# A fused vision-text layer: copies, one bank and two products moved in the latent loop, queries ahead of statistics in the mixture loop, more buffers and a folded norm in the tile loop

### What does this kernel compute?

```
h = concat(patch_embedding(x), txt)                       # 64 x 165 x 256
# latent attention, 16 heads of 16
xn = layernorm(h)
latent = (xn @ W_k + xn @ W_v) @ W_down_kv                # 64 wide
k, v = latent @ W_up_k, latent @ W_up_v
scores = q k^T / 16 * decay(|i - j|);  h = h + softmax(scores) v @ W_o
# mixture of attention heads: 8 experts of width 128, two of them for each token
s = layernorm(h);  a = layernorm(s, ln1_w, ln1_b)
y = s + sum over the 2 chosen e of gate_e * (attention(q_e, k, v, relative table) @ o_w[e] + o_b[e])
# mixture of feed-forward experts: 16 experts, two of them for each token
n = layernorm(y, ln2_w, ln2_b)
out = h + y + sum over the 2 chosen e of gate_e * (relu(n @ w1[e] + b1[e]) @ w2[e] + b2[e])
```

### What does the change do?

1. Latent loop. ScalarE, in place of VectorE, copies piece 2 (74x384) out of bank_p. The third chunk of the output projection goes to bank_p in place of bank_g; it waits for a copy out of bank_p, and turn 0 at t = 0 waits for its add. At t = 1 `latent(n + 1)` moves ahead of turn 4, at t = 2 `keys(n + 1, 2)` ahead of turn 5. The remainders' copy of the latent product (`latR`) comes ahead of the whole one.
2. Mixture loop. VectorE takes the second chunk of queries ahead of `source_variance(n + 2)`.
3. Tile loop. 16 tile buffers in place of eight, with six semaphores: load k waits until tile k - 6 is turned and the results of tile k - 16 are stored. W1 is multiplied once by the norm's weight (two ScalarE passes over 128x2048), the norm's bias goes into b1 by 32 products of one column (TensorE) and one add (VectorE); ScalarE then does one plain copy a tile in place of two products.
4. Sum. Five buffers in place of three.
5. Some semaphores of the setup and of the tail are merged.

```diff
+XS = 6
+XG = 16
+DEEP = 5
...
             def take_latent(p):
                 act.wait_ge(lat_done, at(act, p + 1))
-                nc.scalar.copy(latT[:, :], PJ[0:LAT, 0:PAIR])
-                nc.scalar.copy(latR[:, :, :].rearrange("p a (b r) -> p a b r", b=2), ends_of(PJ[0:LAT, 0:PAIR])).then_inc(lat_ready, 1)
+                nc.scalar.copy(latR[:, :, :].rearrange("p a (b r) -> p a b r", b=2), ends_of(PJ[0:LAT, 0:PAIR]))
+                nc.scalar.copy(latT[:, :], PJ[0:LAT, 0:PAIR]).then_inc(lat_ready, 1)
...
-                    if (t >= 1 and now) or (t == 0 and before_):
-                        latent_turned(n, t)
+                    turned = (t >= 1 and now) or (t == 0 and before_)
+                    if turned:
+                        latent_turned(n, t, 0)
                     if ahead:
                         if t == 1:
                             take_query(n + 1, 1 - par, 0)
                         if t == 3:
                             take_key(n + 1, 1 - par, 3)
+                    if turned:
+                        latent_turned(n, t, 2)
                     if now:
                         latent_exp(n, t, 0)
...
-            for c in range(HALF):
-                last = nc.scalar.activation(xT[:, k % 2, c, :], S_BANKS[k % 2][:, c * FT:(c + 1) * FT], ACT.Identity,
-                                            bias=lnw[:, 3, c:c + 1], scale=lnw[:, 2, c:c + 1])
-            last.then_inc(x_ready, 1)
+            nc.scalar.copy(xT[:, k % 2, :, :].rearrange("p c r -> p (c r)"), S_BANKS[k % 2][:, 0:HALF * FT]).then_inc(x_ready, 1)
...
-                    nc.vector.tensor_tensor(hb[:, par, 2, :], PJ[0:TT, 0:D], hb[:, par, 2, :], ALU.add).then_inc(h1_ready, 1)
+                    nc.vector.tensor_tensor(hb[:, par, 2, :], PT[0:TT, 0:D], hb[:, par, 2, :], ALU.add).then_inc(h1_ready, 1)
...
                     if now:
                         latent_max(n, t, 0)
-                    if turned:
-                        latent_turned(n, t, 2)
...
                     two_experts(n)
+                if ahead:
+                    take_queries(n, 1, k)
                 if ahead2:
                     source_variance(n + 2, par)
                 if ahead:
-                    take_queries(n, 1, k)
                     two_gates(n, par, k)
...
+                if i == 0 and t == 0 and (k is None or k >= 2):
+                    pe.wait_ge(h1_ready, 2 * n - 2)
...
+                    if t == 1 and ahead:
+                        latent(n + 1)
+                    if t == 2 and ahead:
+                        keys(n + 1, 2, lk_ready, n * QUADS + QUADS + 2)
                     if turned:
                         if t != 2:
                             quad_turn(n, t, 4, k)
...
-                        out_project(n - 1, False, h1_ready, 2 * n - 1)
+                        out_project(n - 1, False, lt_dve, (n * QUADS + 2) * 4 + 3 if now else n * QUADS * 4)
...
+            pe.wait_ge(place_ready, pairs)
+            for e in range(EF):
+                for c in range(HALF):
+                    last = mm(CT[:, e:e + 1], w1b[:, e, c * 128:(c + 1) * 128], lnw[:, 3, c:c + 1], start=c == 0, stop=c == 1)
+            last.then_inc(fold_done, 1)
```

More of the change, by code:

```diff
@@ L443, in early_fusion @@
         stored = sem("stored")
-        b2_in = sem("b2_in")
         map_ready = sem("map_ready")
-        pads_out = sem("pads_out")
-        x_got = [sem(f"x_got{b}") for b in range(8)]
+        tail_set = sem("tail_set")
+        fold_done = sem("fold_done")
+        w1_scaled = sem("w1_scaled")
+        x_got = [sem(f"x_got{b}") for b in range(XS)]
         x_turned = sem("x_turned")
@@ L455, in early_fusion @@
         y_out = [sem(f"y_out{b}") for b in range(4)]
-        y_got = [sem(f"y_got{b}") for b in range(3)]
+        y_got = [sem(f"y_got{b}") for b in range(DEEP)]
         summed = sem("summed")
@@ L674, in _ @@
                 sp.wait_ge(y_out[b], 16 * ((tiles - b + 3) // 4))
-            for n in range(3):
+            for n in range(DEEP):
                 load_outputs(n)
@@ L680, in _ @@
                     sp.wait_ge(finished, 16 * n)
-                sp.dma_start(rows[n * PAIR:(n + 1) * PAIR, :].rearrange("(c p) d -> p c d", p=TT), rsd[:, n % 3]).then_inc(finished, 16)
-                if n >= 1 and n + 2 < pairs:
-                    load_residual(n + 2)
-                    load_outputs(n + 2)
+                sp.dma_start(rows[n * PAIR:(n + 1) * PAIR, :].rearrange("(c p) d -> p c d", p=TT), rsd[:, n % DEEP]).then_inc(finished, 16)
+                if n >= 1 and n + DEEP - 1 < pairs:
+                    load_residual(n + DEEP - 1)
+                    load_outputs(n + DEEP - 1)
             sp.wait_ge(finished, 16 * pairs)
@@ L853, in take_values, with latent_turned @@
                 last.then_inc(lv_ready, 1)
-            def latent_turned(n, t):
-                act.wait_ge(lt_done, at(act, n * (QUADS * GROUP) + (t - 1) * GROUP + 1))
-                nc.scalar.copy(lpm[:, (t + 3) % 2 * 4, :], TURN[0][:, 0:WIDE]).then_inc(lt_act, 1)
+            def latent_turned(n, t, i):
+                act.wait_ge(lt_done, at(act, n * (QUADS * GROUP) + (t - 1) * GROUP + i + 1))
+                q = (t + 3) % 2
+                if i == 2:
+                    o, b = lpr[:, 2 * q, :], TURN[0][0:2 * REM, 0:WIDE]
+                else:
+                    o, b = lpm[:, 4 * q, :], TURN[0][:, 0:WIDE]
+                nc.scalar.copy(o, b).then_inc(lt_act, 1)
             def latent_exp(n, t, j):
@@ L1569, in _ @@
             tile_map()
+            dve.wait_ge(fold_done, 1)
+            link(nc.vector.tensor_tensor(w1b[:, :, 256], w1b[:, :, 256], CT[:, 0:EF], ALU.add))
+            linked()
+            dve.wait_ge(w1_scaled, HALF)
             held = {}
@@ L1811, in latent_pair @@
                         if t == 1:
-                            latent(n + 1)
                             keys(n + 1, 0, lat_ready, n + 2)
                         if t == 2:
-                            keys(n + 1, 2, lk_ready, n * QUADS + QUADS + 2)
                             latent_values(n + 1, n * QUADS + QUADS + 3)
```

72 lines of the change are left out of this document (38 added, 34 removed).

### Where does the old version spend its time?

How to read it: one execution, slowest core, us unless ns; L and a number is a source line. 1 busy time by engine, 2 the same in 40 slices (tenths; PEclk the granted TensorE clock), 3 DMA queues, 4 the chain that set the end, 5 groups by cost and what they waited for, 6 DMA issues and landing times.

```text
span 3458.3 us, 62176 instructions
## 1 busy us (share of the span) xinstructions
PE 2754.6 (80%) x20957; PEld 1884.8 (55%) x20957; DVE 2404.0 (70%) x6010; ACT 1648.5 (48%) x5709; POOL 762.7 (22%) x871
## 2 busy tenths in 40 slices
PE   3768888888888888858999999999999997588500
PEld 2435555555555555535666666666666665466400
DVE  3548878888878878836777777777777776555444
ACT  2336767666666666723333333333334332476400
POOL 0000000000000000012333333333333332466400
PEclk9869999999999999979999999999999998799855
DMA  7110000001000001024444445444444442455576
GB/s 195 35 31 23 27 25 25 25 27 34 27 25 25 25 26 35 18 85 131 146 151 150 148 145 153 145 150 148 137 150 151 146 145 86 137 173 171 168 232 216
DMA packets 251493, 353.57 MB, mean 102 GB/s; under 512 B 34791, under 2 KB 218258, under 8 KB 246826
## 3 DMA queue, kind: packets, MB, share of 16 engines
q1 hardware_dynamic: 220970, 289.80, 28.0%
q0 software_dynamic: 27072, 57.96, 5.4%
q10 hardware_dynamic: 3136, 1.84, 0.2%
HBM read 193.42 MB, written 160.25 MB: 102 GB/s over the span
## 4 chain that ended last, share of the span: by engine, by line
DMA 19%; PE 13%; DVE 11%; issue 6%; POOL 3%; SPq 2%; ACT 1%; DVEq 0%; POOLq 0%
PE wide L1845 7%; DMA arena<-h_rows 6%; DMA arena<-token_rows 3%; DMA expert_queries<-arena 3%; DMA token_rows<-arena 2%; DMA arena<-expert_queries,qidx 2%; POOL arena L770 2%; DMA arena<-routed_rows 2%; PE wide L1881 2%; DVE arena L1427 1%; DVE arena L1425 1%; DVE arena L1424 1%; DVE stA L1439 1%; DVE st L1475 1%; DVE resid L1484 1%
## 5 line engine op out<-in xcount | busy, mean ns | idle before, releaser
L867 ACT ACTIVATE arena<-arena 128x165 f32<-128x165 f32 x1536 | 646.0, 424 | 226.5 <-DVE arena L1232 226.5
L1226 DVE TENSOR_TENSOR arena<-wide,decay 128x990 f32<-128x990 f32 x256 | 302.5, 1182 | 182.1 <-PE wide L1696 181.1
L1845 PE MATMUL wide<-ow,arena 128*110 128x256 f32 x1536 | 350.4, 386 | 7.4 <-DVE arena L1427 6.0
L1845 PEld LDWEIGHTS wide<-ow,arena 128*110 128x110 f32 x1536 | 267.8, 178 | 78.4 <-DVE arena L1427 17.2
L720 POOL COPY arena<-arena 128x192 f32<-128x192 f32 x128 | 40.8, 348 | 1182.2 <-DVE arena L1248 1182.2
L1232 DVE TENSOR_REDUCE arena<-arena 128x6 f32<-128x990 f32 x256 | 299.9, 1172 | 0.1
L867 ACT ACTIVATION_READ_ACCUMULATOR arena<-arena 128x1 f32 x1536 | 290.7, 189 | 0.0
L1852 PE MATMUL bank_p<-qw,arena 128*110 128x512 f32 x384 | 196.9, 637 | 62.7 <-DVE arena L1326 62.7
L770 POOL DMA_INDIRECT arena<-expert_queries,qidx x192 | 201.3, 1049 | 191.4 <-DMA expert_queries<-arena 143.3
L1243 DVE COPY arena<-bank_h 128x384 f32<-128x384 f32 (+1 forms) x384 | 209.3, 545 | 1.8 <-PE bank_h L1716 0.9
L747 POOL DMA_INDIRECT routed_rows<-xnf,rows_u x192 | 192.2, 1001 | 61.9 <-issue 56.2
(11 more groups left out here) (259 smaller groups left out, 6173.8 us busy)
## 6 DMA issues: line engine op xcount, KB each, us to landing
expert_queries<-arena SPq DMA_DIRECT2D x96, 440.0 KB
masks<-onehot_rows SPq DMA_DIRECT2D x32, 1320.0 KB, 8.1
rel_span<-arena SPq DMA_DIRECT2D x64, 493.5 KB, 4.0
arena<-routed_rows SPq DMA_DIRECT2D x180, 128.5 KB, 2.3
arena<-h_rows SPq DMA_DIRECT2D x64, 330.0 KB
arena<-token_rows SPq DMA_DIRECT2D x64, 330.0 KB
h_rows<-arena SPq DMA_DIRECT2D x32, 330.0 KB
arena<-rel_span SPq DMA_DIRECT2D x128, 82.5 KB
```

The source lines that it names most:

```text
L867: last = nc.scalar.activation(row, row, ACT.Exp, bias=lmax[:, place, 3 * (j % 2) + s:3 * (j % 2) + s + 1], scale=1.0, accum_out=sums[:, s, ...
L1226: nc.vector.tensor_tensor(lsc[:, place].rearrange("p s (h k) -> p h s k", h=2), both, same, ALU.mult).then_inc(ls_taken, 1)
L1845: i = mm(ACC[j // 2][0:TT, (j % 2) * D:(j % 2 + 1) * D], lhs(j), rhs, start=seq_start and j != 1, stop=last_, skip_group_check=True)
```

### What were the times without the change?

| what | value |
|---|---|
| median of 3 runs | 3451.23 us (3448.03 to 3464.27) |
| profiled execution | 3460.05 us, span 3458.3 us |
| TensorE (PE) busy | 2754.6 us, 80% of the span |
| VectorE (DVE) busy | 2404.0 us, 70% |
| ScalarE (ACT) busy | 1648.5 us, 48% |
| GpSimd (POOL) busy | 762.7 us, 22% |

### Faster or slower?

Change in run time: -5.3%.

The median is 3271.98 us (3268.49 to 3275.63) against 3457.36 before, taken beside it: a ratio of 0.9466 (0.9443 to 0.9489), 185 us less. The forecast was 162 us less. The profiled execution's span fell from 3458.3 to 3266.7 us, 191.6, and the profile says where.

What follows compares the result with a forecast made beforehand. TensorE, with waits, led the latent loop and was 94% busy in the mixture; the tile loop waited for loads, the sum was transfers. -91 - 26 - 41 - 4 = -162 us from 3451.23 gave 3289 us, range 3230 to 3370.

Steps and rivals of the forecast that it cites:

- Chunk in bank_p: Latent loop: the second projection's wait for VectorE's first add goes whole, 1.41 us a pair.
- Copy and products: Latent loop: ScalarE's copy and earlier product and keys save 0.85 us in two quads, 0.68 in the third, each pair.
- the upper end: Latent loop: 3.25 us a pair, -101 us in all, if ScalarE is never late.
- Mixture: Mixture loop: TensorE's 1.97 us wait for queries goes, partly replaced by gathers; 0.88 us a step, -26 us (0 to -69).
- I take the held-up one: Mixture loop: assumed a held-up fifth gather, worth 0.45 us a step on that path, against about 1.45 with a free one.
- Tile loop: Loop over 180 tiles: 16 buffers remove 40.7 us of load waits, 1.36 us a tile, -41 us (-20 to -56).
- the end that I had given to a rival: Tile loop: tiles stay bound by stores landing in four result buffers, only -20 us, 3310 us total; chance 0.05.
- Sum: Last stage: five buffers in place of three save only a start, -4 us (0 to -55).
- As steady as if the engines that take part were full: Sum: transfer share 0.73 early, 0.71 late, read as full engines, so deeper buffers save only a start, -4 us.
- The sign that I had named for being right: Sum: the transfers' share staying unchanged at 0.72 would show the forecast right.
- 11 of 16 engines take part: Sum: 110 partitions use 11 of up to 16 transfer engines, a share of 0.69, with nothing to win.
- The fold: Folding the norm into W1: products take at most 14.7 us, stay hidden behind VectorE's tile map, cost 0 (at most +3).

Runs made afterwards that it cites:

- run 3: Changed kernel with latent product and keys back behind the turns, and VectorE taking the second queries' tile behind the statistics again: 3345.26 us, ratio 0.9667.
- run 2: Changed kernel with VectorE copying the third turned piece again and eight tile buffers again: 3328.51 us, ratio 0.9630.
- run 4: Changed kernel without the W1 fold, two scaled products a tile again, sum's loads and stores cut into 96 and 14 partitions: 3238.31 us, ratio 0.9359.
- run 1: Changed kernel with the output projection's third chunk back in bank_g and three sum buffers again: 3335.25 us, ratio 0.9640.
- run 8: Changed kernel, latent chunk and copy undone, query stores split, logits copied earlier, six result buffers, three sum buffers with own store counts: 3301.59 us, ratio 0.9550.
- run 6: Changed kernel, latent loop keeping only ScalarE's copy, query stores split into 96 and 14 partitions, sum split likewise with three buffers: 3310.51 us, ratio 0.9549.

### Why was the prediction right, and where it wasn't?

The gain forecast was 23 us too small and lay within the range. By the profiles' stages latent loop, mixture and sum were put too small by 19, 5 and 13 us and the tile loop too large by 7, so a part of the misses cancels. By its own steps:

- **Chunk in bank_p**: right as a mechanism, 1.41 forecast, 1.65 measured, alone and beside the others; the 0.24 more has no shown cause.
- **Copy and products**: 0.85 + 0.68 = 1.53 us forecast for both; 3.25 - 1.65 = 1.60 measured. They cover for one another: copy 0.77 alone and 0.38 last, products 1.23 alone and 0.84 last. ScalarE's late copy at the second quad is where it was put. The sum of 3.25 a pair is the upper end, which I had given to a ScalarE that is never late. It is late (0.41 us at turn 2), so the number of that end came without its condition, mostly by the chunk. 103 of the stage's 110 us lie between the first and the last pair, the rest at its ends, which I hadn't counted.
- **Mixture**: the wait that the step removes was right, and the size (-26 against -31, as run 3 returns), but the working was not, and that the size came near is luck. "I take the held-up one" failed: a gather ahead of the sixth was held in 8 of 30 steps, not in all, since the ordinary step differs from the one that I took as its twin: there the masked product began 21.86 us after the head and the gather 22.25, here the product begins 22.90 after it and the gather 22.66. And the next wait was not the gather alone (0.8 us a step, where I had named 1 to 2) but the logits' copy, 0.77 us a step, which takes the clock with it in some steps.
- **Tile loop**: -41 forecast, -34 measured. The buffers are the cause (run 2), the fold and the single copy worth nothing (run 4). The term was too large by the wait for the four result buffers, the end that I had given to a rival: with six the loop takes 242 us, below the 247.8 that the forecast without any wait makes of the table's 288.5.
- **Sum**: the step that failed. "As steady as if the engines that take part were full" read a steady share as a full queue and left -4; depth gave -17, and run 1 took 16 of it back. The share rose by 0.02 only, the rate by a tenth, since a packet took 46.7 ns in place of 50.3. The sign that I had named for being right, an unchanged share, came true while the stage moved, so it couldn't tell. That 11 of 16 engines take part was right (0.69 in run 4), and what I drew from it, nothing to win by depth, was not. Why packets are slower with three buffers stays open: it isn't the stores' order (run 8) and not the idle engines (run 6, where depth still gave 16 us).
- **The fold**: hidden by 2 us, at 13.8 us for the products against a bound of 14.7.

### What carries over to other kernels?

A share of transfer time that stays the same doesn't say that the rate is at its end, since the time of a packet can change: change the depth or the shape of the transfers, and see whether the rate moves. Where two engines race within 0.3 us, as the gather and the masked product here, count over all steps how often each comes first before one step is taken as the rule. Steps that shorten different waits of one chain don't add up (0.77 and 0.38 for the same copy), so undo each both alone and last.

### What did the runs show of the hardware?

Cutting a transfer of 110 partitions into 96 and 14 raised the rate in the sum from 250 to 306 GB/s, with the 14 on a second queue, and let the first gather, which waits for the queries' stores, start 1.0 us earlier. With five buffers in place of three a packet of 991 bytes took 46.7 ns in place of 50.3, at nearly the same share. An indirect gather that started more than 0.04 us into a masked product ended 0.80 to 0.84 us after that product. A signal written behind an indirect gather in POOL's program came before that gather had begun; a small write of POOL's own, behind it, came 0.94 us after its start.
